# Attention and a routed expert layer on one core: unpadded sorted rows kept turned on chip, weights as the stationary operand

## The chip, the core and the metric

The kernel runs on one core of one Trainium2 chip. The metric is the time of one execution on the device, in microseconds. The kernel before took 279.0 us (median of 3 runs, 278.65 to 279.74). Engines are named as in the profile: PE (TensorE) with PEld (its weight loads), DVE (VectorE), ACT (ScalarE), POOL (GpSimd), SP (SyncE, which here only issues DMAs).

## The reference, cut to what matters

The input x is 2 x 512 x 256. An attention block comes first, then a mixture of 32 experts of which each token takes 4, and a shared expert that every token takes:

```python
x = layernorm(x + attn(x))                    # attn(x) has its own residual in it
flat = x.reshape(1024, 256)
scores = sqrt(softplus(flat @ router_w.T))
idx = top_k(scores + expert_bias, 4)          # 4 experts of 32 per token
p = scores at idx, divided by their sum
def swiglu(x, wg, wu, wd):                    # wg, wu: 128 x 256, wd: 256 x 128
    g = clip(x @ wg.T, -7, 7); u = clip(x @ wu.T, -7, 7)
    return silu(g) * u @ wd.T
out = sum over the chosen e of p[e] * swiglu(flat, expert e) + swiglu(flat, shared)
x = layernorm(x + out)
```

There are 1024 x 4 = 4096 pairs of a token and an expert. Every matrix product of the experts and of the attention's expansion is made of three matmuls on float16 parts (high x high, high x low, low x high), which is the helper `three`, line 383.

## The kernel before, in words

Everything up to the routing (attention, first layer norm, router) is the same in both kernels. While it runs, ACT and DVE split each expert's weights into float16 parts (L1046, L643), so that all 33 experts lie in `w_hi` and `w_lo` when the expert part begins.

The routing sorts the 4096 pairs by expert. Each expert's rows are padded to a whole number of tiles of 128 rows; 64 tiles hold the worst case, and all 64 are computed whatever the routing gives. `token` holds, for each of the 64 x 128 places, the token's number. `slot_i` holds, for each token and choice, the place.

A tile goes through these steps, in a software pipeline that each engine walks in its own written order:
- POOL gathers the tile's 128 rows of x1 from DRAM, one indirect DMA (L349), up to 8 tiles ahead.
- PE turns them with two float32 transposes (`turn_rows`, L497); ACT takes the high part (L1188) and DVE the low part (L884).
- PE makes gate and up with six matmuls of 256 columns (`gate_up_mm`); the turned rows are the stationary operand and the expert's weights move. DVE clips (L890), ACT takes silu (L1192), DVE multiplies (L900).
- PE turns the result h (`turn_h`, L507); ACT and DVE split it again (L1196, L895).
- PE multiplies it with the down weights, three matmuls of 256 columns (`down_mm`); ACT copies the result (L1203) and SP stores the tile in DRAM (L325).

The expert's place in `w_hi` and `w_lo` is a number that is only known at run time, so the moving operand's address comes from a register of PE's sequencer. The registers are loaded 12 at a time, once for 8 tiles (`weights_of`), and one or two register instructions compute each address. The eight tiles of the shared expert follow the 64 in the same pipeline.

At the end POOL gathers, for every token tile and choice, 128 rows of results from DRAM: 32 indirect DMAs (L360). DVE adds each times its share (`add_expert`, L991), and the second layer norm is made tile by tile and stored.

## Time and profile before

| what | value |
|---|---|
| median of 3 runs | 279.0 us (278.65 to 279.74) |
| the profiled execution | 277.9 us |
| its span, first to last instruction | 276.0 us |
| mean granted TensorE clock | 0.843 of full speed |
| busy PE / DVE / ACT / POOL | 67% / 75% / 56% / 37% of the span |
| chain that ended last, by engine | PE 45%, DVE 17%, POOL 11%, DMA 10%, issue 8%, ACT 6% |
| chain by line | PE L383 22%, POOL L360 11%, DMA of the experts' weights 6% |

Durations below come from the profiled execution (277.9 us), which has 1.9 us outside its span. An engine's rows give the time at which an instruction starts and how long it takes; a matmul's duration holds the way through the array too, so the distance from one start to the next tells what a stream of them costs, and not the duration. Register instructions of a sequencer have no rows and are not counted as busy; they show only as distance between the rows around them.

### The profile page before, as it was taken

To read this page: it belongs to the slowest core of one execution; us is meant where nothing else is said; L and a number is where in the kernel's file an instruction comes from. 1 tells how busy PE (TensorE), PEld (TensorE's weight loads), DVE (VectorE), ACT (ScalarE), POOL (GpSimd) and SP (SyncE) were. 2 spreads that over 40 slices of the span, in tenths; PEclk is the share of its full clock that TensorE was granted. 3 is DMA by queue.
4 is the path that set the end of the run, shared out by engine and by line. 5 is a ranking of instruction groups with operands and counts; after the bars stand their busy time and mean duration, and the time that the engine had idled before them with its cause. 6 is when DMAs were issued, how large, how long until landed. Compare 5 with 4: busy or idle time off the path is not lost.

```text
span 276.0 us, 5346 instructions
## 1 busy us (share of the span) xinstructions
PE 185.5 (67%) x1316; PEld 143.5 (52%) x1317; DVE 206.3 (75%) x626; ACT 154.6 (56%) x449; POOL 101.3 (37%) x102
## 2 busy tenths in 40 slices
PE   0599972999978363066899889898899979300000
PEld 0344430678967242053788879797798857100000
DVE  2896678488898888932789788787888859875662
ACT  2697667357666420312778768787777765321222
POOL 0000031000020000017777777776762017777760
PEclk9999995599997757555999999999999999955555
DMA  6846664634655600003255564452322233344441
GB/s 199 336 167 214 184 215 119 171 113 125 174 160 146 219 19 0 1 0 97 62 147 158 172 178 131 148 155 91 105 85 95 97 116 96 100 123 138 119 123 63
DMA packets 23359, 35.62 MB, mean 129 GB/s; under 512 B 4901, under 2 KB 16302, under 8 KB 23344
## 3 DMA queue, kind: packets, MB, share of 16 engines
q1 hardware_dynamic: 18736, 27.03, 30.4%
q0 software_dynamic: 4608, 8.41, 11.4%
q8 instruction: 7, 0.11, 0.2%
q14 instruction: 8, 0.07, 0.1%
HBM read 29.12 MB, written 10.49 MB: 143 GB/s over the span
## 4 chain that ended last, share of the span: by engine, by line
PE 45%; DVE 17%; POOL 11%; DMA 10%; issue 8%; ACT 6%; POOLq 1%; SPq 0%; ACTq 0%; DVEq 0%
PE bank L383 22%; POOL w_hi L360 11%; DMA w_in<-in_experts 6%; PE bank L497 5%; PE bank L453 5%; DVE w_lo L643 4%; PE bank L439 3%; PE bank L507 3%; PE bank L418 2%; PE bank L557 2%; ACT w_hi L1046 1%; DMA x_sb<-in_x 1%; DMA w_hi<-slot_rows,slot_i 1%; ACT hT L1058 1%; DMA val<-x_rows,token 1%
## 5 line engine op out<-in xcount | busy, mean ns | idle before, releaser
L349 POOL DMA_INDIRECT val<-x_rows,token x64 | 64.0, 1001 | 64.1 <-DVE token L879 42.2
L383 PE MATMUL bank<-w_hi,hT 128*128 (+1 forms) x288 | 60.4, 277 | 1.1 <-DVE hT L884 0.8
L1188 ACT ACTIVATE hT<-bank 128x256 f16<-128x256 f32 x72 | 27.5, 384 | 29.8 <-PE bank L497 28.2
L360 POOL DMA_INDIRECT w_hi<-slot_rows,slot_i x32 | 31.5, 985 | 27.5 <-DMA slot_rows<-hT 18.0
L383 PE MATMUL bank<-w_lo,hT 128*128 (+1 forms) x144 | 39.8, 276 | 0.0
L643 DVE SCALAR_TENSOR_TENSOR w_lo<-w_in,w_hi 128x768 f16<-128x768 f32 x33 | 33.3, 1022 | 7.5 <-ACT w_hi L1046 7.4
L884 DVE TENSOR_TENSOR hT<-bank,hT 128x256 f16<-128x256 f32 x72 | 30.3, 421 | 7.8 <-ACT hT L1188 7.8
L383 PE MATMUL bank<-w_hi,x_sb 128*128 (+1 forms) x144 | 35.1, 273 | 0.6 <-DVE locT L940 0.3
L1046 ACT ACTIVATE w_hi<-w_in 128x768 f16<-128x768 f32 x33 | 27.5, 836 | 9.2 <-DMA w_in<-in_experts 8.9
L890 DVE TENSOR_SCALAR x_sb<-bank 128x256 f32<-128x256 f32 x72 | 30.0, 416 | 2.3 <-PE bank L383 1.5
L383 PEld LDWEIGHTS bank<-w_hi,hT 128*128 128x128 f16 x288 | 28.6, 99 | 5.1 <-DVE hT L884 1.1
L497 PE MATMUL bank<-cst,val 128*128 128x128 f32 x128 | 25.3, 280 | 5.1 <-DMA val<-x_rows,token 5.1
L900 DVE TENSOR_TENSOR x_sb<-x_sb 128x128 f32<-128x128 f32 x72 | 21.0, 292 | 9.9 <-ACT x_sb L1192 6.8
L507 PE MATMUL bank<-cst,x_sb 128*128 128x128 f32 x72 | 20.6, 286 | 8.0 <-issue 5.3
L1203 ACT ACTIVATE hT<-bank 128x256 f32<-128x256 f32 x64 | 24.5, 384 | 1.8 <-PE bank L383 1.2
L1192 ACT ACTIVATE x_sb<-x_sb 128x128 f32<-128x128 f32 x72 | 21.8, 303 | 3.0 <-DVE x_sb L890 2.9
L895 DVE TENSOR_TENSOR x_sb<-bank,x_sb 128x128 f16<-128x128 f32 x72 | 20.5, 285 | 3.6 <-ACT x_sb L1196 3.5
L1196 ACT ACTIVATE x_sb<-bank 128x128 f16<-128x128 f32 x72 | 19.4, 269 | 3.9 <-PE bank L507 3.7
L497 PEld LDWEIGHTS bank<-cst,val 128*128 128x128 f32 x128 | 16.4, 145 | 6.6 <-issue 4.8
L383 PE MATMUL bank<-w_lo,x_sb 128*128 (+1 forms) x72 | 19.6, 273 | 0.0
L1235 ACT ACTIVATE p_sb<-gl,nt,rs 128x256 f32<-128x256 f32 x8 | 4.8, 599 | 23.6 <-DVE nt L1006 23.6
L337 POOL COPY ex_w<-sc 128x4096 f16<-128x4096 f16 x1 | 3.6, 3593 | 38.6 <-PE bank L383 38.6
(146 smaller groups left out, 375.6 us busy)
## 6 DMA issues: line engine op xcount, KB each, us to landing
w_in<-in_experts SPq DMA_DIRECT2D x33, 384.0 KB, 3.5
slot_rows<-hT SPq DMA_DIRECT2D x64, 128.0 KB
x_sb<-in_x SPq DMA_DIRECT2D x2, 512.0 KB, 4.7
x_rows<-z_sb SPq DMA_DIRECT2D x8, 128.0 KB, 3.2
val<-x_rows,token POOLq DMA_INDIRECT x64, 2.8
out<-p_sb SPq DMA_DIRECT2D x8, 128.0 KB, 2.6
cst<-in_consts SPq DMA_DIRECT2D x1, 740.5 KB, 7.6
ex_w<-in_expand SPq DMA_DIRECT2D x1, 576.0 KB, 4.9
```

Source lines behind the costliest of these rows:

```text
L349: pool.indirect_dma_start(xg[:, m % AHEAD, :], None, x1_dram.ap(), bass.IndirectOffsetOnAxis(ap=token[:, m:m + 1], axis=0), bounds_check=B ...
L360: pool.indirect_dma_start(yg[:, n, :], None, y_rows, bass.IndirectOffsetOnAxis(ap=slot_i[:, n:n + 1], axis=0)).then_inc(yg_in[t] if t < T ...
L383: mm = pe.matmul(dst, lefts[c][a_], rights[c][b_], start=(c == 0 and a_ + b_ == 0), stop=(c == n - 1 and a_ == 1))
L497: mm = pe.transpose(bank[XT[j % 2]][:, c * P:(c + 1) * P], rows[:, c * P:(c + 1) * P], ident)
L507: pe.transpose(bank[HT[j % 2]][:, 0:P], hh[:, j % 2, :], ident).then_inc(ht_done, 1)
L643: dve.scalar_tensor_tensor(out=w_lo[:, cols], in0=w_in[:, e % RING, :], scalar=UP, in1=w_hi[:, cols], op0=ALU.mult, op1=ALU.subtract).then ...
L884: dve.tensor_tensor(xT[:, j % 4, D:2 * D], bank[(2, 7)[j % 2]][:, 0:D], xT[:, j % 4, 0:D], ALU.subtract).then_inc(xt_ready, 1)
L890: dve.tensor_scalar(gu[:, j % 2, :], bank[(3, 4)[j % 2]][:, 0:2 * I], ALPHA * UP, -ALPHA * UP, ALU.min, ALU.max).then_inc(clipped, 1)
L1046: act.activation(w_hi[:, e * WE:(e + 1) * WE], w_in[:, e % RING, :], ACT.Copy, scale=UP).then_inc(whi_ready, 1)
L1188: act.activation(xT[:, j % 4, 0:D], bank[(2, 7)[j % 2]][:, 0:D], ACT.Copy).then_inc(xth_ready, 1)
L1192: act.activation(sg[:, j % 2, :], gu[:, j % 2, 0:I], ACT.Silu, scale=1.0 / UP).then_inc(silu_ready, 1)
L1203: act.activation(y_sb[:, j % 4, :], bank[j % 2][:, 0:D], ACT.Copy, scale=1.0 / (UP * UP)).then_inc(y_ready, 1)
```

## The change

The expert part is written anew; three things change in it at once.

**Rows.** The sorted rows are no longer padded: the 4096 places are 32 tiles of 128 rows. POOL gathers 32 tiles instead of 64. PE turns two at a time, and the turned rows stay on chip, in `xd`, as high and low parts for all 4096 places. An expert's rows may start anywhere in `xd`. The work goes in 64 steps of 128 rows, two to a unit. A step is a pair of numbers, an expert (`w_row`) and a first row (`r_row`); an expert with n rows has n/128 steps, rounded up, and the last one reads past its rows into the next expert's, whose own step later overwrites what was written there. All 64 steps are done, the unused ones on a pad behind the rows.

**Matmuls.** The weights are the stationary operand, read in pieces of 128 columns at an address from a register, and the rows move, 128 columns at a time, at an address from another register. Gate and up come out turned, so h needs no transpose. A unit has 24 matmuls for gate and up and 12 for down. The loops over tiles on PE, DVE and ACT are written out.

**Results.** The down product also comes out turned. ACT puts it at the step's first row in `yd` (4096 places, on chip). When a pair of tiles is final, PE turns it back (`turn_back`), DVE or ACT copies it to a ring of four, and POOL scatters the two tiles to the DRAM row of their token and choice, `home`. This begins when unit 20 of 36 is at work and goes on at one pair of tiles per unit. At the end SP loads each token tile's four results with one plain DMA of 512 KB, in place of POOL's 32 gathers.

The shared expert goes first, in four units of 256 tokens, which need no gather. Several buffers share one region now (`front`, `middle`, `rings`), and the list of tokens is made with half the number of tiles.

```diff
-SLOTS = 64
+TILES = ROWS // P
+STEPS = 64
+PAIRS = STEPS // 2
+SHARED = T // 2
+UNITS = SHARED + PAIRS
-AHEAD = 8
+AHEAD = 6
...
+        xd = front[:, 0:2 * WIDE].bitcast(F16).rearrange("p (a n) -> p a n", a=2 * DC)
+        yd = middle[:, 0:2 * WIDE].rearrange("p (c n) -> p c n", c=DC)
```

ROWS is 4096, the number of sorted rows, and LAST_SLOT below is UNITS + 4. At the end SP waits for all scatters and loads:

```diff
+            for j in range(4):
+                sp.wait_ge(homed[j], 16 * TILES // 4)
+            for t in range(T):
+                sp.dma_start(yg[:, t * K:(t + 1) * K, :], y_rows[t]).then_inc(yg_in[t], 16)
```

POOL, behind its gathers:

```diff
+            for j in range(TILES):
+                pool.wait_ge(y_odd if j // 2 % 2 else y_even, j // 4 + 1)
+                pool.indirect_dma_start(
+                    y_dram.ap(), bass.IndirectOffsetOnAxis(ap=home[:, j:j + 1], axis=0),
+                    y_sb[:, j % 4, :], None).then_inc(homed[j % 4], 16)
```

PE. BLOCK is 4 units; `step_values` loads 8 numbers of `w_row` and 8 of `r_row`, and `twos_needed(pair)` is pair + 1, at most 16:

```diff
+            def weights_of(expert, j):
+                if isinstance(expert, int):
+                    return [w[:, expert * WE + j * P:expert * WE + (j + 1) * P] for w in (w_hi, w_lo)]
+                return [w[:, bass.ds(expert + j * P, P)] for w in (w_hi, w_lo)]
...
+            def gate_up_mm(u, experts, rows):
+                if u >= 2:
+                    pe.wait_ge(clipped, u - 1)
+                n = 2 * cols_of(u) // len(experts)
+                for half in range(2):
+                    for i, expert in enumerate(experts):
+                        dst = bank[GU[u % 2]][:, (half * len(experts) + i) * n:(half * len(experts) + i + 1) * n]
+                        mm = three(dst, [weights_of(expert, 2 * c + half) for c in range(DC)], rows[i])
+                mm.then_inc(gu_done, 1)
...
+            for s in range(LAST_SLOT):
+                pair = s - SHARED
+                if s == 2:
+                    step_rows_mm()
+                    pe.wait_ge(te_loaded, 2)
+                if 0 <= pair < PAIRS and pair % BLOCK == 0:
+                    step_values(pair)
...
+                elif s < UNITS:
+                    pe.wait_ge(xt_ready, twos_needed(pair))
...
+                    gate_up_mm(s, rows_of[pair][0],
+                               [[[xd[:, part * DC + c, bass.ds(r, W)] for part in range(2)] for c in range(DC)]
+                                for r in rows_of[pair][1]])
+                for b in turned_back_in(s):
+                    turn_back(b, s)
+                for b in turned_in(s):
+                    turn_rows(b)
+                if 0 <= s - 2 < UNITS:
+                    down_mm(s - 2, rows_of[s - 2 - SHARED][0] if s - 2 >= SHARED else None)
```

DVE; `clip` and `low_rows` are both of 128 x 512, and `turned_in(s)` is the pair of tiles that unit s + 2 needs:

```diff
+            for s in range(LAST_SLOT):
...
+                if s < UNITS:
+                    clip(s)
+                for b in turned_in(s - 1):
+                    low_rows(b)
+                if 1 <= s <= UNITS:
+                    low_h_of(s - 1)
+                if s < UNITS:
+                    gate_times_up(s)
...
+                for b in turned_back_in(s):
+                    if b % 2 == 0:
+                        take_back(b)
```

How PE's instructions stand. The first piece is one tile of the kernel before, from inside its loop: L507 is `turn_h`, the rows of L383 are `gate_up_mm`. ISA and REGISTER_ALU are register instructions that PE's sequencer carries out itself.

```order
L507 MATMUL bank<-cst,x_sb 128x128 [waits hh_ready]
L501 REGISTER_ALU
L383 ISA [waits xt_ready]
L383 MATMUL bank<-w_hi,hT 128x256
L383 REGISTER_ALU
L383 MATMUL bank<-w_lo,hT 128x256
L383 MATMUL bank<-w_hi,hT 128x256
L383 ISA
L383 MATMUL bank<-w_hi,hT 128x256
L383 REGISTER_ALU
L383 MATMUL bank<-w_lo,hT 128x256
L383 MATMUL bank<-w_hi,hT 128x256
```

With the three matmuls of `down_mm` and two transposes this makes 12 matmuls and six or seven register instructions for a tile. The second piece is from `gate_up_mm` of a unit of the changed kernel (L447 is `three` there, `front` holds the turned rows, `w_hi` and `w_lo` are the stationary operand): first a product whose row address is computed too, then one that reuses it.

```order
L447 ISA
L447 MATMUL bank<-front,w_hi 128x128
L447 ISA
L447 MATMUL bank<-front,w_hi 128x128
L447 REGISTER_ALU
L447 MATMUL bank<-front,w_lo 128x128
L447 ISA
L447 MATMUL bank<-front,w_hi 128x128 x2
L447 REGISTER_ALU
L447 MATMUL bank<-front,w_lo 128x128
```

A unit has four products of the first kind and four of the second for gate and up, and four of the second for down: 16 ISA, 12 REGISTER_ALU, 36 matmuls, and four transposes. Two tiles before had 18 matmuls twice as wide, six transposes and 12 to 14 register instructions.

On POOL, before: 64 gathers, then a wait for all stores, then 32 gathers of results.

```order
L349 DMA val<-x_rows,token 128x256 [waits token_ready,x1_stored]
L349 DMA val<-x_rows,token 128x256 x7
L349 DMA val<-x_rows,token 128x256 [waits xt_done] x56
L360 DMA w_hi<-slot_rows,slot_i 128x256 [waits y_stored2,y_stored1,y_stored3,y_stored0,slots_ready]
L360 DMA w_hi<-slot_rows,slot_i 128x256 x31
```

And in the changed kernel: 32 gathers, then 32 scatters (L424), two for each pair of tiles that was turned back.

```order
L417 DMA logit_work<-x_rows,token 128x256 [waits token_ready]
L417 DMA logit_work<-x_rows,token 128x256 x5
L417 DMA logit_work<-x_rows,token 128x256 [waits xt_done] x26
L424 DMA choice_rows<-cst,home 4097x256 [waits y_even,home_ready]
L424 DMA choice_rows<-cst,home 4097x256 [waits y_even]
L424 DMA choice_rows<-cst,home 4097x256 [waits y_odd] x2
```

The scatters stand inside the loop's time, and none of POOL's work is left for after them.

## Rows read from the trace of the kernel before

**Rows 1.** The page's slices of 6.9 us: PE busy and its clock, in tenths.

```profile
PE   0599972999978363066899889898899979300000
PEclk9999995599997757555999999999999999955555
```

**Rows 2.** By stage: length, PE, PEld, DVE, ACT, POOL busy (x), clock, DMA, GB/s.

```profile
152.00:210.00 58.00, 53.87 (x480) 47.84 (x480) 48.28 (x160) 44.27 (x160) 41.71 (x42) 1.00 0.42 130
239.00:276.00 37.00, 0.00 (x0) 0.00 (x0) 21.46 (x79) 8.04 (x24) 22.18 (x23) 0.52 0.39 112
```

**Rows 3.** Timeline of PE, one tile: start us, us, engine, line, instruction [idle before].

```profile
206.07 0.28 PE L383 MATMUL bank<-w_hi,hT 128*128 x1
...
206.73 0.38 PE L497 MATMUL bank<-cst,val 128*128 128x128 f32 x2
206.95 0.27 PE L383 MATMUL bank<-w_hi,x_sb 128*128 x1
...
207.39 0.27 PE L383 MATMUL bank<-w_hi,hT 128*128 x1
```

**Rows 4.** Timeline of PE around two loads of 12 registers.

```profile
151.25 0.27 PE L383 MATMUL bank<-w_hi,x_sb 128*128 x1
152.51 0.33 PE L507 MATMUL bank<-cst,x_sb 128*128 128x128 f32 x1 [0.98 <-issue]
...
209.79 0.27 PE L383 MATMUL bank<-w_hi,x_sb 128*128 x1
210.38 0.30 PE L507 MATMUL bank<-cst,x_sb 128*128 128x128 f32 x1 [0.32 <-issue]
```

**Rows 5.** Timeline of PEld right behind the second of these loads.

```profile
210.35 0.14 PEld L507 LDWEIGHTS bank<-cst,x_sb 128*128 128x128 f32 x1 [0.57 <-DVE x_sb L900]
210.50 0.10 PEld L383 LDWEIGHTS bank<-w_hi,hT 128*128 128x128 f16 x1
210.60 0.10 PEld L383 LDWEIGHTS bank<-w_lo,hT 128*128 128x128 f16 x1
210.63 0.21 PEld L383 LDWEIGHTS bank<-w_hi,hT 128*128 128x128 f16 x2
```

**Rows 6.** Timeline of PE in the routing, matmuls without register addresses.

```profile
106.39 0.22 PE L531 MATMUL bank<-oh,sc 128*128 128x128 f16 x1
106.44 0.18 PE L533 MATMUL bank<-oh,sc 128*128 128x32 f16 x1
106.47 0.22 PE L531 MATMUL bank<-oh,sc 128*128 128x128 f16 x1
```

**Rows 7.** The page's groups on POOL: busy us, mean ns of one | idle before, releaser.

```profile
L349 POOL DMA_INDIRECT val<-x_rows,token x64 | 64.0, 1001 | 64.1 <-DVE token L879 42.2
L360 POOL DMA_INDIRECT w_hi<-slot_rows,slot_i x32 | 31.5, 985 | 27.5 <-DMA slot_rows<-hT 18.0
```

**Rows 8.** DVE work of 512 and of 256 columns: a timeline row, a group of the page.

```profile
24.50 0.69 DVE L658 TENSOR_TENSOR w_lo<-hT,w_hi 128x512 f16<-128x512 f32 x1 [0.37 <-ACT w_hi L1060]
L890 DVE TENSOR_SCALAR x_sb<-bank 128x256 f32<-128x256 f32 x72 | 30.0, 416 | 2.3 <-PE bank L383 1.5
```

**Rows 9.** The chain that ended last, its final gather: start us, us, what.

```profile
266.94 3.02 DMA w_hi<-slot_rows,slot_i
```

**Rows 10.** The page's DMA issues: KB each, median us from issue to landing.

```profile
x_sb<-in_x SPq DMA_DIRECT2D x2, 512.0 KB, 4.7
```

**Rows 11.** Timeline of DVE at the end: first adds of the first, third and last tile.

```profile
238.29 0.52 DVE L991 SCALAR_TENSOR_TENSOR gl<-w_hi,pk,locT 128x256 f32<-128x256 f32 x1
244.00 0.48 DVE L991 SCALAR_TENSOR_TENSOR gl<-w_hi,pk,locT 128x256 f32<-128x256 f32 x1
267.66 0.48 DVE L991 SCALAR_TENSOR_TENSOR gl<-w_hi,pk,locT 128x256 f32<-128x256 f32 x1
```

**Rows 12.** Timeline before the first tile: the token list, PE's first turn.

```profile
121.77 0.23 DVE L879 SCALAR_TENSOR_TENSOR token<-bank,beyond 128x64 int32<-128x64 f32 x1
126.03 0.66 PE L497 MATMUL bank<-cst,val 128*128 128x128 f32 x2 [4.55 <-DMA val<-x_rows,token]
```

## What I predicted, before the changed kernel had run

> **What bounds the kernel now.** I read the slices of the span first, then busy time by stage, then one tile on PE's timeline, then the chain at the end. The slices [rows 1] show three parts: up to slice 18 (125 us) attention and routing, which the change leaves nearly alone; then PE at 8 to 9 tenths until slice 34; then nothing on PE. In the second part PE is busy 53.87 of 58 us [rows 2]. One tile there lasts from 206.07 to 207.39, 1.32 us, and that is 12 matmuls or transposes 0.11 us apart: the six of gate and up take 0.66 (206.07 to 206.73), two transposes 0.22 [rows 3]. So PE's stream is the bound. POOL is next to it: a gather costs 1.0 us and 0.3 between two, 1.3 in all (41.71 us busy for 42 gathers in 58 us) [rows 2, 7]. 64 tiles are 84 us. In the third part POOL's 32 gathers of results, 985 ns each [rows 7], are the chain; the last lands at 269.96 [rows 9], and DVE ends the work 6 us later.
>
> **Start of the expert part.** The token list is ready at 121.77 + 0.23, PE's first turn at 126.03 [rows 12]. The changed routing has half as many tiles in one list operand and less ahead of it; I take PE free for the first shared unit at 120. A shared unit has 18 matmuls of 256 columns, 1.96 us by rows 3 and 3.9 at half clock; the clock stands at 5 tenths in slices 16 to 18 [rows 1]. Four units are 8 to 16 us; in unit 2 PE also waits for the step numbers, which DVE makes behind other work. I take 16, so pair 0 stands at 136. The gathers, there from 126, are covered.
>
> **One unit of the loop: the stream.** 36 matmuls of 128 columns and 4 transposes replace 18 of 256 and 6 transposes. Without register addresses, a matmul of 128 columns and one of 32, each with its own weight load, take 0.08 together (106.39 to 106.47), 0.05 of it the wide one [rows 6]. So the stream is 36 x 0.055 + 4 x 0.11 = 2.4 us against 2.62 for two tiles. By this alone the loop would gain 7 us.
>
> **One unit: the sequencer.** The addresses are what I think decides. Right behind a register load PE's queue is empty, and rows 5 show the sequencer's own pace: from the transpose's weight load (210.35) over one ISA to the next (210.50) 0.15; over one REGISTER_ALU (210.60) 0.10; over none (210.63) 0.03. The last row merges two loads into 0.21 us: the second, 0.10 long and behind an ISA, starts 0.11 after the first. So a weight load and matmul cost 0.11 to 0.15 behind an ISA, 0.10 behind a REGISTER_ALU, 0.03 behind neither. A tile of before had six or seven register instructions: some 0.7 to 1.0 us, hidden under 1.32 of stream. A unit now has 16 ISA, 12 REGISTER_ALU, 8 plain matmuls and 4 transposes: 16 x 0.11 to 0.15 + 12 x 0.10 + 12 x 0.03 = 3.3 to 4.0 us. That is more than the stream's 2.4, and nothing covers it, since it is PE's own queue. I take 3.5, nearer to the lower end, as the 0.15 came behind a wait.
>
> **The loads of step numbers.** Two loads of 8 registers stand ahead of every fourth unit. A load of 12 left PE idle from 209.90 to 210.38, 0.48 us, with matmuls still queued, and from 151.36 to 152.51, 1.15 us, with a branch [rows 4]. With the queue empty I take 0.9 each (bounds 0.5 and 1.15): 16 x 0.9 = 14 us (8 to 18).
> The Trainium skill, "Runtime: NRT & Kernel Launch", section "Instruction fetch mechanics", puts a register's load at about 200 ns from HBM, which would be 16 x 1.6 = 26 us; these registers come from on chip, and 12 of them in 0.48 to 1.15 us contradict it here.
>
> **Waits in the first 16 units.** A unit's gate and up need a pair of tiles whose `low_rows` stands behind `clip` of the unit before on DVE. From the end of gate and up: about 0.2 until DVE starts (a matmul's 0.27 less its 0.11 of stream, and the handover), `clip` and `low_rows` 0.69 each by the row of 512 columns [rows 8], together 1.55. PE has transposes and down meanwhile, 1.2. Rest 0.35 in 12 units, the other four have loads there: 4 us. DVE's sum for a unit, two of 512 (0.69) and two of 256 (0.42) [rows 8], is 2.2, below 3.5. POOL has two gathers or scatters per unit, 2.6, also below.
>
> **The clock.** PE streams 2.4 us in 3.95 and stands still 1.8 at each load. In slices 13 to 18 PE's busy share is 0 to 6 tenths and the clock 5 to 7 tenths [rows 1]. At half clock a unit's stream is 36 x 0.107 + 4 x 0.22 = 4.7 us. I take 5 us for stretches behind loads; bounds 0 and 32 x (4.7 - 3.5) = 38.
>
> **The end.** Behind the last down product (time E): put, turn back and copy about 2.4 us. POOL is the late one: the last four pairs of tiles are turned back within about 3 us and ask for 8 scatters, 8 x 1.3 = 10.4 us from about E - 1. I price a scatter as the gather; no row shows one (bounds 0.7 and 2.6 for one, half and twice). The last lands 2 us after its 1.0 us of issue [rows 9], E + 11. Then the first 512 KB DMA, 4.7 us [rows 10]: E + 16. Then DVE's tiles at (244.00 - 238.29) / 2 = 2.9 us, seven of them, and 276.0 - 267.66 = 8.4 for the last [rows 11]: 28.7. That assumes that the loads keep up, 512 KB in 2.9 us. So the span ends at E + 45. Before, from PE's last work (about 238) to the end there were 38 us: taking POOL's 32 gathers away uncovers DVE's own 29 us, and the scatters and loads stand ahead of it.
>
> **The sum.** 136 + 32 x 3.5 (112) + 14 + 4 + 5 = 271; two last downs with four products each, 2; so E = 273, and the span 318. With 1.9 outside the span 320, against 277.9 of the profiled execution of before; the median there was 1.1 higher, so 321. I predict 320, slower by 15%.
>
> **Rivals.**
> - The sequencer is not the bound, and the kernel is not slower (7%). Place: PE's queue in the loop. The sequencer would run ahead while the array streams, and the unit is set by POOL's 2.6 and, in the first half, by gate and up 1.3 + 1.55 = 2.9. For: before, half as many register instructions cost nothing visible [rows 3]. Against: rows 5. The time is 136 + 16 x 2.9 + 16 x 2.6 + 4 for loads + 2 + 45 + 2 = 277. It decides below (278 - 136 - 2 - 45 - 2) / 32 = 2.9 us a unit, loads included; with better clock in the shared units it reaches 268.
> - Weight loads of 128 columns are not hidden behind matmuls of 128 columns (7%). Their rows are 0.10 long [rows 5]. A unit is 36 x 0.10 + 0.44 = 4.0, and the time 320 + 32 x 0.5 = 336. Against it stands rows 6, where two loads and two matmuls take 0.08.
> This is the direction of the Trainium skill's "TensorE: Matmul & The Clock Gate", section "Back-to-back issue gap": a sustained stream of weight load and matmul at N = 128 takes about 81 ns each, not 56. By it the stream is an estimated 36 x 0.081 + 0.44 = 3.4 us a unit, and even with free registers the loop would be slower than before. Rows 6 disagree with it in a short burst; a long one is not in this trace.
> - The clock stays at half through the loop (8%): 4.7 + 0.45 a unit, 136 + 165 + 2 + 45 + 2 = 350. For: PE with gaps had half clock in slices 14 and 16 to 18. Against: slices 19 on.
>
> **Chances and range.** Forecast 78%, then 7, 7 and 8. Its own range: units of 3.1 to 3.8, loads 8 to 18, end 40 to 50, gives 297 to 335. The 80% range reaches a little beyond to either side: 288 to 338. About 0.5% is what a measurement of this kernel can tell from no change: faster by more 5%, within 2%, slower 93%.
>
> **What would show it.** In the changed trace: matmuls of the loop in uneven steps, about 0.11 behind a register instruction and 0.055 or less otherwise, gate and up lasting 2.4 us at full clock; a stop of about 1.8 us ahead of every fourth unit; half clock, if anywhere, behind the stops; POOL idle between gathers; at the end eight scatters in a row behind PE's last work. It is wrong if the steps are an even 0.055 (registers cost nothing), an even 0.08 to 0.10 (weight loads), or if a unit with its loads stays under 2.9 us.

## The result

The changed kernel takes 319.97 us (median of 4 runs, 319.73 to 321.97), the kernel before 278.82 us beside it (277.19 to 279.74). The ratio is 1.150, with an interval of 1.145 to 1.156: slower by 41 us. The profiled execution of the changed kernel took 321.97 us, its span is 320.2 us. In some groups below one execution ran longer at a lower granted clock than its fellows; medians and ratios are made without it.

The slices of the span of the changed kernel, as in [rows 1]:

```profile
PE   0699919999826355998998989798989989610000
...
PEclk9999965999965557799997989989797979955555
```

PE's loop runs at 7 to 9 tenths from 128 to 272 us: 18 slices of 8 us, where [rows 1] have 16 of 6.9. That is 34 of the 41 us, and PEclk shows dips in it that [rows 1] don't have. The stages by time (PE, PEld, DVE, ACT, POOL busy, PEclk, DMA share, GB/s), to be held against [rows 2]:

```profile
136.00:200.00 64.00, 57.67 (x567) 45.64 (x567) 29.45 (x60) 26.14 (x65) 20.92 (x23) 0.95 0.17 49
200.00:270.00 70.00, 63.58 (x636) 50.64 (x635) 28.26 (x58) 25.26 (x73) 19.59 (x20) 0.90 0.11 39
```

In the loop no engine but PE is busy half of the time. The page's groups (busy us, mean ns of one, idle time of the engine before them and what ended it):

```profile
L447 PE MATMUL bank<-front,w_hi 128*128 x512 | 77.5, 234 | 13.0 <-issue 9.6
L1016 DVE TENSOR_SCALAR rings<-bank 128x512 f32<-128x512 f32 x36 | 24.9, 692 | 80.1 <-PE bank L447 80.1
...
L424 POOL DMA_INDIRECT choice_rows<-cst,home x32 | 31.2, 976 | 70.6 <-DVE cst L1044 57.7
```

DVE waited 80.1 us for PE in front of `clip` (L1016) alone, and POOL waited for DVE and PE: in the loop the others wait for PE. What PE itself waits for stands in PE's timeline of the changed kernel, one unit behind a load of step numbers (start, duration; [idle before]):

```profile
152.56 0.35 PE L447 MATMUL bank<-front,w_hi 128*128 x2 [1.33 <-issue]
...
152.95 0.40 PE L447 MATMUL bank<-front,w_hi 128*128 x2
...
153.38 0.35 PE L447 MATMUL bank<-front,w_hi 128*128 x2
...
154.23 0.28 PE L447 MATMUL bank<-front,w_hi 128*128 x2
...
154.46 0.28 PE L447 MATMUL bank<-front,w_hi 128*128 x2
...
155.22 0.63 PE L558 MATMUL bank<-cst,logit_work 128*128 128x128 f32 x4
155.68 0.28 PE L447 MATMUL bank<-rings,w_hi 128*128 128x128 f16 x2
...
155.85 0.27 PE L447 MATMUL bank<-rings,w_hi 128*128 128x128 f16 x2
...
156.76 0.35 PE L447 MATMUL bank<-front,w_hi 128*128 x2 [0.25 <-DVE front L1009]
```

Read the starts. At 152.56, 152.95 and 153.38 begin triples of products with three register instructions: 0.39 to 0.43 us per triple (a triple is the three products of `three`). At 154.23 and 154.46 begin triples with two: 0.24. The down products from 155.68 on also have two each, but are 0.17 apart: their register work was done while the four transposes of 155.22 streamed for 0.46 us. Gate and up last 2.66 us here (152.56 to 155.22) and 2.5 to 2.7 in other units. From one unit to the next it is 4.20 here, with the wait; where nothing is waited for it is 3.95, which DVE's `clip` shows further down (250.66 to 254.61). At the front stands the stop for the load, 1.33 us of idle time, and at 156.76 the wait for `low_rows`.

The end of the changed kernel, in the chain of waits (start, duration, what ran):

```profile
274.08 0.97 POOL choice_rows L424
275.35 0.97 POOL choice_rows L424
...
285.56 2.44 DMA choice_rows<-cst,home
288.07 3.80 DMA w_hi<-choice_rows
```

PE's last down product ends at 276.7. From 274.08 on ten scatters follow one another 1.28 us apart, eight of them behind that product, the last one issued at 285.56; the first load is issued at 288.07, DVE's first addition starts at 291.97 and the work ends at 320.2.

### The profile page after: what moved, and what is told of

Same layout as the page of the kernel before. It is cut to its first block, busy times and chain, and to the rows that moved or that the text cites. A ratio compares the mean times of both kernels' runs of the same rounds, so it can differ in the third digit from the quotient of the medians.

```text
span 320.2 us, 6035 instructions
## 1 busy us (share of the span) xinstructions
PE 224.7 (70%) x1808; PEld 167.9 (52%) x1808; DVE 186.7 (58%) x484; ACT 138.5 (43%) x333; POOL 67.4 (21%) x71
## 4 chain that ended last, share of the span: by engine, by line
PE 48%; DVE 25%; DMA 12%; issue 6%; ACT 5%; POOL 2%; SPq 1%; POOLq 0%; DVEq 0%; ACTq 0%
PE bank L447 34%; DMA front<-in_experts 6%; DVE rings L1016 4%; DVE w_lo L733 4%; PE bank L517 3%; DVE middle L1118 3%; PE bank L503 3%; DVE front L1009 3%; POOL choice_rows L424 2%; PE bank L568 2%; PE bank L482 2%; DMA out<-rings 2%; DMA middle<-in_expand 2%; ACT rings L1391 1%; ACT w_hi L1173 1%
## 5 line engine op out<-in xcount | busy, mean ns | idle before, releaser
L447 PE MATMUL bank<-front,w_hi 128*128 x512 | 77.5, 234 | 13.0 <-issue 9.6
L1016 DVE TENSOR_SCALAR rings<-bank 128x512 f32<-128x512 f32 x36 | 24.9, 692 | 80.1 <-PE bank L447 80.1
L447 PEld LDWEIGHTS bank<-front,w_hi 128*128 x512 | 40.8, 100 | 34.5 <-issue 17.7
L447 PE MATMUL bank<-front,w_lo 128*128 x256 | 57.9, 228 | 0.0
L424 POOL DMA_INDIRECT choice_rows<-cst,home x32 | 31.2, 976 | 70.6 <-DVE cst L1044 57.7
L417 POOL DMA_INDIRECT logit_work<-x_rows,token x32 | 30.8, 963 | 55.8 <-PE bank L558 29.7
L733 DVE SCALAR_TENSOR_TENSOR w_lo<-front,w_hi 128x768 f16<-128x768 f32 x33 | 33.3, 1020 | 7.7 <-ACT w_hi L1173 7.5
L1173 ACT ACTIVATE w_hi<-front 128x768 f16<-128x768 f32 x33 | 27.6, 838 | 10.9 <-DMA front<-in_experts 10.9
L447 PE MATMUL bank<-rings,w_hi 128*128 128x128 f16 x256 | 29.6, 234 | 0.1
L447 PE MATMUL bank<-rings,w_lo 128*128 128x128 f16 x128 | 26.7, 231 | 0.0
L447 PEld LDWEIGHTS bank<-front,w_lo 128*128 x256 | 25.8, 101 | 1.0
L447 PEld LDWEIGHTS bank<-rings,w_hi 128*128 x256 | 21.1, 106 | 2.7 <-issue 0.9
L447 PE MATMUL bank<-w_hi 128*128 128x512 f16 (+1 forms) x36 | 14.4, 399 | 3.0 <-DVE w_lo L748 2.7
L447 PE MATMUL bank<-w_lo,w_hi 128*128 128x512 f16 (+1 forms) x36 | 14.2, 394 | 0.0
L447 PE MATMUL bank<-w_hi,w_lo 128*128 128x512 f16 (+1 forms) x36 | 14.2, 393 | 0.0
L447 PEld LDWEIGHTS bank<-rings,w_lo 128*128 x128 | 13.5, 105 | 0.2
```

Of the source, the lines that this page charges most:

```text
L417: pool.indirect_dma_start(xg[:, j % AHEAD, :], None, x1_dram.ap(), bass.IndirectOffsetOnAxis(ap=token[:, j:j + 1], axis=0)).then_inc(gath[ ...
L424: pool.indirect_dma_start(y_dram.ap(), bass.IndirectOffsetOnAxis(ap=home[:, j:j + 1], axis=0), y_sb[:, j % 4, :], None).then_inc(homed[j % ...
L447: mm = pe.matmul(dst, lefts[c][a_], rights[c][b_], start=(c == 0 and a_ + b_ == 0), stop=(c == n - 1 and a_ == 1))
L733: dve.scalar_tensor_tensor(out=w_lo[:, cols], in0=w_in[:, e % RING, :], scalar=UP, in1=w_hi[:, cols], op0=ALU.mult, op1=ALU.subtract).then ...
L1016: dve.tensor_scalar(gu[:, u % 2, 0:n], bank[GU[u % 2]][:, 0:n], ALPHA * UP, -ALPHA * UP, ALU.min, ALU.max).then_inc(clipped, 1)
L1173: act.activation(w_hi[:, e * WE:(e + 1) * WE], w_in[:, e % RING, :], ACT.Copy, scale=UP).then_inc(whi_ready, 1)
```

## The experiments

The kernel before, run beside them, took 278.3 to 279.0 us in each group of runs. My theory: PE's queue of instructions sets the loop, because a register instruction and the product behind it take about 0.12 us of the sequencer while a product of 128 columns streams in 0.055; the loads of step numbers add stops. The rivals: the weight loads or the shape of the matmuls, the clock, the waits for other engines, the end.

**Constant addresses.** Each unit takes its weights and rows from fixed places, and no step number is loaded; the number and shape of all matmuls and transfers stay.

```diff
-                    rows_of[pair + i] = (ws[2 * i:2 * i + 2], rs_[2 * i:2 * i + 2])
+                    rows_of[pair + i] = ([(2 * (pair + i) + k) // 2 for k in range(2)], [64 * (2 * (pair + i) + k) for k in range(2)])
```

> The changed kernel with constant addresses for the stationary and the moving operand of the 32 units on PE (step k takes expert k/2 and row 64k), so the 28 register instructions of a unit and the 16 register loads on PE are gone; ACT still puts its results at addresses from registers. The output is not the layer's. Theory (PE's sequencer and its register loads bound the loop): gate and up 24 x 0.055 = 1.3 us, units of 2.9 us in the first 16 (gate and up, then clip and low_rows on DVE 1.55) and 2.6 in the last 16 (POOL's two scatters): a time of about 269 us, ratio 0.96 to before, starts 0.055 to 0.06 apart, no stops every fourth unit. Rival (weight loads of 128 columns not hidden): starts 0.08 to 0.10 apart, units of 3.4 to 4.0, a time of 291 to 310 us. Rival (POOL, DVE or ACT bound the loop of the changed kernel): no change, 320 us.

Measured: 270.74 us (268.19 to 271.65), ratio 0.969 (0.962 to 0.976). The slowdown is gone, and more than it. PE's timeline of this kernel, one unit of the first half:

```profile
152.06 0.29 PE L447 MATMUL bank<-front,w_hi 128*128 128x128 f16 x2 [0.27 <-DVE front L1009]
...
152.24 0.28 PE L447 MATMUL bank<-front,w_hi 128*128 128x128 f16 x2
...
153.41 0.61 PE L558 MATMUL bank<-cst,logit_work 128*128 128x128 f32 x4
...
154.96 0.28 PE L447 MATMUL bank<-front,w_hi 128*128 128x128 f16 x2 [0.27 <-DVE front L1009]
```

A triple takes 0.17 us, 24 products 1.35 (152.06 to 153.41): 0.056 each, weight load included. So in this stream the weight loads are hidden behind products of 128 columns, and the rival that they are not falls. A unit is 2.90 us (152.06 to 154.96) and PE waits 0.27 in it for `low_rows`. PE's last down product ends at 227.1, 49.6 us before that of the changed kernel, and the whole is 49.2 us shorter. In its last part this kernel isn't held by PE alone: the scatters begin only at 193.3 and follow one another without a gap from 213.0 to 236.4, and PE waits 6.9 us in 5 times for ACT's results in front of `turn_back` (3.1 in 2 times in the changed kernel). So the 49 us are, if anything, less than what the registers and loads cost PE.

**Part of the registers.** Once only the rows' address comes from a register (8 register instructions per unit, one load per four units), once only the weights' (24, one load). The changed kernel has 28 and two loads.

```diff
+                    rows_of[pair + i] = ([(2 * (pair + i) + k) // 2 for k in range(2)], rs_[2 * i:2 * i + 2])
...
+                    rows_of[pair + i] = (ws[2 * i:2 * i + 2], [64 * (2 * (pair + i) + k) for k in range(2)])
```

> The changed kernel with constant addresses of the weights on PE and row addresses still from registers: 8 register instructions for a unit instead of 28, and one register load for four units instead of two. The output is not the layer's. Theory (sequencer): a unit needs 0.26 us for each of four products with a row address and 0.165 for the other eight, so gate and up 1.7 and the whole unit 3.3 in the first half and 3.0 in the second, loads included: about 282 us, ratio 1.01. Rival (it is having any register instruction, or the register loads, that costs, not their number): 300 us or more.

> The changed kernel with constant row addresses on PE and weight addresses still from registers: 24 register instructions for a unit instead of 28, one register load for four units instead of two. The output is not the layer's. Theory (each register instruction of PE costs 0.11 to 0.14 us where it is not covered): four less in a unit 0.5 us, a load less 0.65 for four units: 32 x 0.5 + 8 x 0.65 = 21 us, about 299 us, ratio 1.07; the products with two ISA go from 0.39 to about 0.24 us. Rival (weights from registers are no burden, moving operands from registers are): as a_const, about 270 us.

Measured: 276.95 us (274.7 to 278.7), ratio 0.993 (0.990 to 0.997), and 295.61 us (294.82 to 296.56), ratio 1.063 (1.056 to 1.069). Both are 3 to 5 us below what I expected. PE's timelines, first of the kernel with the rows' registers, then of the one with the weights':

```profile
152.14 0.22 PE L447 MATMUL bank<-front,w_lo 128*128 x1
...
152.39 0.22 PE L447 MATMUL bank<-front,w_lo 128*128 x1
...
153.22 0.22 PE L447 MATMUL bank<-front,w_lo 128*128 x1
...
153.39 0.22 PE L447 MATMUL bank<-front,w_lo 128*128 x1
```

```profile
151.80 0.22 PE L447 MATMUL bank<-front,w_lo 128*128 128x128 f16 x1
...
152.03 0.22 PE L447 MATMUL bank<-front,w_lo 128*128 128x128 f16 x1
...
154.20 0.22 PE L447 MATMUL bank<-rings,w_lo 128*128 128x128 f16 x1
...
154.37 0.22 PE L447 MATMUL bank<-rings,w_lo 128*128 128x128 f16 x1
```

In the first, the four triples with two register instructions are 0.245 apart and the ones with none 0.17. In the second every triple of gate and up has two and takes 0.24. So a triple takes 0.17 with none, 0.24 with two, 0.39 with three: two pairs of register instruction and product at 0.12, the third product rides along, or three pairs at 0.13. The down products' triples with two (154.20, 154.37) are covered, as in the changed kernel. The cost isn't proportional: over constant addresses, 8 instructions per unit and a load per four units cost 6.2 us in all, 24 and a load 24.9, 28 and two loads 49.2. Two things make the last step steep. The third register instruction of a triple adds 0.15 us where the first two together added 0.07. And the second load adds to a stop of which the first was partly covered: from one start of `clip` to the next it is some 4.0 us with the load and 3.55 without in the first half of the second kernel, 0.45 for one load, and 5.45 and 3.95 in the changed one, 1.5 for two.

**Wider steps.** Steps of 256 rows and 48 units with one step each, step numbers loaded once in eight units; some buffers move to make room, and nothing is left out. A product then streams in 0.109 us.

```diff
-W = 128
-STEPS = 64
-PAIRS = STEPS // 2
+W = 256
+STEPS = 48
+PAIRS = STEPS
```

> The changed kernel with steps of 256 rows: 48 steps, one for a unit, matmuls of 256 columns, 14 register instructions for a unit, six blocks of 8 units with two register loads each. Nothing of the computation is left out. PE's loop has 48 x 18 x 256 columns instead of 64 x 18 x 128, half as many again, but 672 register instructions instead of 896. Theory (sequencer): gate and up 2 x 0.40 + 2 x 0.33 = 1.5 us, units of 3.0 in the first 16 (wait for clip and low_rows), 2.1 in the middle 16, 2.6 (POOL) in the last 16, 9 us of loads: 133 us against 139, so a time of about 312 us, faster than the changed kernel by 2 to 3%. Rival (the number of columns that PE streams is the bound): 94 us of stream instead of 63, slower than the changed kernel, 350 us.

Measured: 311.11 us (309.28 to 312.98), ratio 1.115 (1.107 to 1.123). A unit in the second half takes 2.05 us, the stream's 18 x 0.109 plus little: the registers are covered. But 48 units of 256 rows stand where 32 did, and in the first half a unit takes 3.1 us, with waits for DVE in it, so the gain is 9 us only. PE's last work ends at 266.9 instead of 276.7, and from there to the end it is 44.2 us, as in the changed kernel.

**The wait for `low_rows`.** In the changed kernel and in the wide one, DVE makes the next tiles' low part ahead of `clip`; nothing is left out.

```diff
-                if s < UNITS:
-                    clip(s)
                 for b in turned_in(s - 1):
                     low_rows(b)
+                if s < UNITS:
+                    clip(s)
```

> The changed kernel with DVE's low_rows of the next pair placed ahead of clip of this unit; nothing is left out. In the changed kernel 12 units of the first half wait 0.25 to 0.35 us for low_rows (idle time of PE put down to DVE front L1009). My theory: these waits are real path and vanish, 12 x 0.28 = 3.4 us, so about 316.5 us against 320. First rival: clip and with it ACT's sigmoid and the product gate times up come 0.7 us later, the transposes of h then wait instead, and the time is the same within 1 us. Second rival: PE's register work for the next unit ran during the wait and has to be paid now, so less than half of it, about 1.5 us, comes back.

> The changed kernel with steps of 256 sorted rows (48 units with one step each) and with DVE's low_rows ahead of clip; nothing is left out. Wide steps alone gave 311.1 us and low_rows first alone 315.0 us, against 320. In the trace of the wide one PE's waits for low_rows come to 7.1 us and for clip 1.1 us. If the waits are path there too, 305 us; rival (ACT and DVE have less room with 48 units, so that h comes late instead): 310 or more.

Measured: 314.99 us (312.6 to 316.13), ratio 1.129 (1.124 to 1.134), against 320: the waits were path and came back, 5 us where their sum was 3.1. PE's timeline of this kernel, the start of two units, shows what comes on top:

```profile
137.08 0.27 PE L447 MATMUL bank<-front,w_hi 128*128 x2
...
137.24 0.28 PE L447 MATMUL bank<-front,w_hi 128*128 x2
...
140.16 0.28 PE L447 MATMUL bank<-front,w_hi 128*128 x2
```

Triples with three register instructions start 0.16 apart here and the unit lasts 3.08 us, where the changed kernel has 0.39 and 4.23 (138.85 to 143.08). Ahead of these two units stand down products of the shared expert, 256 columns wide and at fixed addresses. The sequencer gains a lead under them and keeps it. The changed kernel has the same down products there, but the wait for `low_rows` comes behind them, and after it the triples go at the sequencer's pace: the lead is lost. With wide steps 311.93 us (311.08 to 313.14), ratio 1.121 (1.112 to 1.129): no gain, a miss. What PE waited for in that kernel (us in total, times, longest):

```profile
PE bank L448 <- DVE front L1010: 7.6, 14, 0.9
```

The same wait was 7.1 us in 16 times with wide steps alone: putting one piece of DVE's work ahead of another did not make it shorter there. DVE's timeline of the kernel with both shows what holds `low_rows` (L1010) now:

```profile
155.11 0.69 DVE L1010 TENSOR_TENSOR front<-bank,front 128x512 f16<-128x512 f32 x1 [1.03 <-ACT front L1326]
...
158.33 0.69 DVE L1010 TENSOR_TENSOR front<-bank,front 128x512 f16<-128x512 f32 x1 [1.03 <-ACT front L1326]
```

It waits 1.03 us for ACT's high part of the same tiles, which needs PE's transposes, and these stand behind gate and up: a chain from PE over ACT and DVE back to PE that lasts 3.22 us per unit, longer than the 3.1 with wide steps alone. That the chain sets the pace is read from this trace and was not tested further.

**The kernel before without registers.** In the kernel before, PE takes the weights of fixed experts and loads no step numbers; its hardware loop stays.

```diff
-                _, es = nc.values_load_multi_w_load_instructions(
-                    te_row[0:1, bass.ds(m - back, back + count)], engines=[mybir.EngineType.PE],
...
-                return {first - back + i: parts_at(e) for i, e in enumerate(es)}
+                return {first - back + i: parts_at(i * WE) for i in range(back + count)}
```

> The kernel before, with PE's register instructions and its loads of step numbers taken out of the loop: every step takes the weights of fixed experts (0, 1, 2, ...), so the result is not the layer's, but every matmul, wait and transfer is as before. Sequencer theory: before the change a tile had six or seven register instructions (0.7 to 1.0 us) beside 1.32 us of stream, so they were free; only the stops at the loads go, six of about 1.15 and one of 0.5, 7 us, of which a part is POOL's next limit (64 gathers at 1.3 are 83 us from 126, which is 209 against PE's present end at 238, so POOL does not bound it): about 271.5 us. Rival (a register instruction always costs PE 0.11 us, hidden or not): 32 x 13 x 0.11 = 46 us less would be the wish, bounded by POOL at about 255. Rival (the loads are hidden anyway): no change, 278.

**The kernel before, its loop on PE written out.** The loads and the register instructions stay; the branch and the waits against register values go. Nothing is left out.

```diff
-            with pe.Fori(1, SLOTS // AHEAD - 1) as n:
-                ws = weights_of(0, AHEAD * n, 4, AHEAD)
-                arrived = [pe.snap(16 * n + 16), pe.snap(16 * n + 32)]
-                for j in range(AHEAD):
-                    step(AHEAD * n + j, j, SLOT_RUN, ws, arrived)
+            for n in range(1, SLOTS // AHEAD - 1):
+                ws = weights_of(AHEAD * n, AHEAD * n, 4, AHEAD)
+                for m in range(AHEAD * n, AHEAD * (n + 1)):
+                    step(m, m, SLOT_RUN, ws, {(m + 2) // AHEAD: 16 * ((m + 2) // AHEAD + 1)})
```

> The kernel before, with PE's loop over the step slots written out instead of a hardware loop, so that the branch and the semaphore waits against register values go; nothing is left out. In the trace of before, a stop of PE with load, branch and register waits is 1.15 us (151.36 to 152.51) and one without a branch is 0.48 us (209.90 to 210.38). If the branch makes the difference, 6 stops get 0.67 us shorter: 4 us less, about 274.5 us. Rival: the queue depth ahead of the load makes the difference and not the branch, then 278 as before. Second rival: eight times as much code for PE has to be fetched, with stops of its own: slower than 279.

Measured: 271.43 us (270.1 to 272.92), ratio 0.974 (0.969 to 0.980), and 273.62 us (271.49 to 274.94), ratio 0.982 (0.977 to 0.987). Taking out all register instructions and loads gives 7 us, as much as the stops at the loads: the six instructions of a tile were free. Writing the loop out gives 5 us, and this is the fastest kernel here that computes the layer, 46 us below the changed one. The summary of PE's waits between 136 and 240 us of the kernel before has this row, and neither of the two others has one with "issue":

```profile
PE bank L507 <- issue: 5.3, 7, 1.0
```

The load of 12 registers in the kernel that is written out, at the place of [rows 4]:

```profile
151.20 0.27 PE L383 MATMUL bank<-w_hi,x_sb 128*128 x1
151.56 0.30 PE L507 MATMUL bank<-cst,x_sb 128*128 128x128 f32 x1
```

From 151.20 to 151.56 it is 0.36 us where 0.11 would be usual, against 1.26 in [rows 4] at the same time. The load itself lasts 0.85 us there in the median and 1.02 before; most of it is covered, since the sequencer is ahead of the array: this load begins at 150.7, half a us before the product at 151.20 starts.
The Trainium skill, "Runtime: NRT & Kernel Launch", section "Instruction fetch mechanics", says that a taken branch stalls the engine when its target is not in the stretch of instructions already fetched. No run here shows such a stall: the kernel with constant addresses keeps the branch and has no stop at it, so here the branch by itself costs nothing that reaches the array; the branch with the load behind it did. Writing the loop out took away the branch and the waits against register values at once, and which of the two made the stop longer stays open.

**More registers in the kernel before.** To the written-out kernel four register instructions per tile are added (ten instead of six), with a register that holds 0 or 1 in the address of the left operands.

```diff
-                xs = [[xT[:, j % 4, (part * DC + c) * P:(part * DC + c + 1) * P] for part in range(2)] for c in range(DC)]
+                z, off = (w[DC + 1], 1) if len(w) > DC + 1 else (0, 0)
+                xs = [[xT[:, j % 4, bass.ds(z + max(0, (part * DC + c) * P - off), P)] for part in range(2)] for c in range(DC)]
...
+                return {first - back + i: parts_at(e) + [pe.snap(e // (WE * (E // 2)))] for i, e in enumerate(es)}
```

> The kernel before with its loop written out, as in the run before this one (273.6 us), and four more register instructions on PE's queue per tile, ten instead of six: the left operands of gate, up and down are addressed through a register that holds 0 or 1, so these products read one column off and the result is not the layer's; every matmul, wait and transfer stays. In the changed kernel and its variants a triple of products took 0.17 us without a register instruction, 0.245 with one and 0.39 with two, so 0.1 + 0.145 for each. Sequencer theory: a tile's register work was 0.3 + 6 x 0.145 = 1.2 us and hidden under 1.31 us of stream, and is now 0.3 + 10 x 0.145 = 1.75 us, with the transposes 1.8, so 0.5 us a tile uncovered, in some 62 tiles 31 us: about 304 us. Rival (only rows of 128 columns suffer, since a weight load and matmul of 256 columns always cover the register work): 274 us, no change. Rival (each instruction costs 0.11 to 0.15 whether or not something hides it): 4 x 0.13 x 64 = 33 us as well, but then the kernel with no register instruction would have been 30 us or more faster than before, and it was 6 us faster.

Measured: 282.61 us (282.02 to 284.53), ratio 1.015 (1.007 to 1.024): 9 us slower than with six, not 31. My formula of a fixed 0.1 per triple and 0.145 per instruction was wrong, and it miscounted: the triples of 0.24 and 0.39 us have two and three register instructions, not one and two. PE's timeline of this kernel:

```profile
176.52 0.27 PE L383 MATMUL bank<-w_hi,hT 128*128 x1
...
177.64 0.27 PE L383 MATMUL bank<-w_hi,x_sb 128*128 x1
178.61 0.30 PE L508 MATMUL bank<-cst,x_sb 128*128 128x128 f32 x1 [0.70 <-issue]
178.95 0.28 PE L383 MATMUL bank<-w_hi,hT 128*128 x1
179.07 0.27 PE L383 MATMUL bank<-w_lo,hT 128*128 x1
```

From 176.52 to 177.64 the products go at 0.11, the stream's own pace, with a register instruction in front of nearly each. Behind the stop, where the queue is empty, they go at 0.12 (178.95 to 179.07). So a pair of register instruction and product takes the sequencer 0.12, which a product of 256 columns (0.109) covers almost entirely. More than half of the 9 us are the stops at the loads: 0.97 us from 177.64 to 178.61, and in the summary 5.1 us in 7 times, where the kernel with six has none. Most of the rest lies in the four tiles behind each stop, some 0.4 us for the four by the starts of `clip`. With ten the sequencer is hardly ahead of the array when the load comes: the load begins at 177.5, 0.1 us before the product at 177.64 starts, where with six it was 0.5. The edit also puts 12 register instructions behind each load, one for each expert; the transpose starts within 0.1 us of the load's end, so they don't make the stop itself, and some of the time behind it may be theirs. The loads of 12 registers themselves (count, then ns: shortest, median, longest), first of the kernel with six register instructions, then of the one with ten:

```profile
L580 PEldq TENSOR_LOAD <-te_row x8: 777/852/869, 127.6 to 204.3; - x8
```

```profile
L582 PEldq TENSOR_LOAD <-te_row x8: 784/1050/1086, 128.4 to 213.6; - x8
```

Of the difference of 0.61 us 0.2 is a longer load, the rest is cover that is gone.

**The end of the kernel before.** POOL's 32 gathers of results become eight plain transfers of 512 KB by SP, as in the changed kernel, but with no scatters ahead of them.

```diff
+            for t in range(T):
+                sp.dma_start(yg[:, t * K:(t + 1) * K, :],
+                             y_dram.ap()[t * K * P:(t + 1) * K * P, :].rearrange("(k p) d -> p k d", p=P)).then_inc(yg_in[t], 16)
...
-                    pool.indirect_dma_start(
-                        yg[:, n, :], None, y_rows,
-                        bass.IndirectOffsetOnAxis(ap=slot_i[:, n:n + 1], axis=0)).then_inc(yg_in[t] if t < T - 1 else yg_last[k], 16)
```

> The kernel before, with POOL's 32 gathers of results at the end replaced by eight plain transfers of 512 KB on SP's queue, as the changed kernel has them, but without its scatters: the rows come in the order they lie in, so the result is not the layer's. My theory: POOL's 32 x 1.28 = 41 us hid DVE's 8 tiles (28 to 29 us). PE's last work ends at about 238, the first transfer lands at about 244 (results stored, then 4.7 us), then DVE 28.5: the span ends at 272.5, less 3.5 to 5 us against before, so about 274 us; if the last stores of results are in DRAM earlier than I think, 269. Rival (POOL's gathers were the only limit): the transfers move 4 MB in 8 x 2.9 = 23 us and the rest vanishes: 262 or less. Rival (nothing gained): 278.

Measured: 268.19 us (266.75 to 270.23), ratio 0.961 (0.956 to 0.966), nearer to the 269 I named as the lower case, since the transfers were done before PE was. DVE's timeline of this kernel, its rows with a wait behind 240 us:

```profile
240.83 0.42 DVE L937 SCALAR_TENSOR_TENSOR locT<-bank,z_sb 128x256 f32<-128x256 f32 x1 [0.27 <-PE bank L380]
...
264.43 0.16 DVE L995 SCALAR_TENSOR_TENSOR nt<-mv,rs 128x1 f32<-128x1 f32 x1 [0.50 <-ACT rs L1032]
```

From its last work on one of PE's products (240.83) to the end of the span (268.4) DVE waits once, for 0.50 us: 27.6 us nearly without a break. So at best 10 of the 41 us of POOL's gathers can be had by the change's new end, and the changed kernel has to put the last scatters and the loads in front of DVE's 28.

## Why the prediction came out, and what in it did not

I predicted 320 us and 320 was measured. The mechanism held, but that the number came out to the microsecond is luck: the largest term was 13 us too small, and the others together were too large by nearly as much.

- **The start.** Pair 0's gate and up began at 134.7, against 136. The token list and the four shared units cost what I took; 1.3 us of spare.
- **The unit at the sequencer.** The mechanism is the one I named, by the timelines above and by the constant addresses, but I took 3.5 us of a range of 3.3 to 4.0 and it is 3.95, outside the 3.1 to 3.8 that my own range allowed. The step that failed is the choice within the range: I leaned to the lower end because the row with 0.15 came behind a wait. That row has two register instructions in front of it, as the order of PE's instructions above shows, and I counted one. Triples with three register instructions take 0.39 to 0.40, the upper end of what my rows gave (two products at 0.11 to 0.15 and one at 0.10), and gate and up about 2.6 instead of 2.4. I also counted the down products' register work as uncovered, and it is covered by the transposes ahead of them; what I had not counted is some 0.2 us from the end of one unit to the next's first product. Without loads and waits the units of the loop take 3.90 us in the mean, so in 32 units this is 13 us too little.
- **The loads.** 1.5 us for two, against 1.8, and the first pair of loads lies ahead of 134.7: 10.5 us in the loop instead of 14. Each load of 8 registers has a duration of about 0.59 us in the trace.
- **The waits in the first half.** PE waited for `low_rows` 3.1 us in 11 times, and the experiment gave back 5.0, with the lead that the waits had cost; predicted 4.
- **The clock.** It falls to half in six of the eight blocks of four units, for 3.4 us each, behind the stop at the loads, as I said, but it costs next to nothing, against 5. At half clock much of the stream is slower than the sequencer, so the sequencer gets ahead, and when the clock is back the products go at the stream's pace for a while. PE's timeline of the changed kernel at such a place:

```profile
259.23 0.42 PE L447 MATMUL bank<-front,w_hi 128*128 x2
...
259.55 0.42 PE L447 MATMUL bank<-front,w_hi 128*128 x2
...
262.00 0.28 PE L447 MATMUL bank<-front,w_hi 128*128 x2
...
262.17 0.28 PE L447 MATMUL bank<-front,w_hi 128*128 x2
```

From 259.23 a triple takes 0.32, half clock, where the sequencer needs 0.24 for its two register instructions; from 262.00 a triple takes 0.17, although it has three. Two stretches of four units, each from one start of `clip` to another and with one stop at the loads in it (length, busy times, clock, DMA):

```profile
149.95:167.92 17.97, 15.80 (x161) 12.15 (x161) 7.83 (x16) 8.02 (x20) 7.56 (x8) 1.00 0.21 61
167.92:185.90 17.98, 16.21 (x162) 13.24 (x162) 7.83 (x17) 8.02 (x20) 7.57 (x8) 0.91 0.22 61
```

The clock stays up in the first and falls in the second, and they last the same. In the second half, in a stretch where PE waits for nothing but the loads, DVE's starts of `clip` are:

```profile
250.66 0.69 DVE L1016 TENSOR_SCALAR rings<-bank 128x512 f32<-128x512 f32 x1 [2.35 <-PE bank L447]
254.61 0.69 DVE L1016 TENSOR_SCALAR rings<-bank 128x512 f32<-128x512 f32 x1 [1.75 <-PE bank L447]
260.44 0.69 DVE L1016 TENSOR_SCALAR rings<-bank 128x512 f32<-128x512 f32 x1 [4.23 <-PE bank L447]
264.07 0.69 DVE L1016 TENSOR_SCALAR rings<-bank 128x512 f32<-128x512 f32 x1 [1.43 <-PE bank L447]
```

A plain interval is 3.95 us; the one that holds the stop and the fall is 5.83 and the next 3.63, together 9.46; two plain ones and 1.5 for the loads are 9.4.
- **The end of PE's work.** 276.7 against 273, from the terms above: 142.0 us behind the start of pair 0, where the sum had 137. The profiled execution is also 2.0 us longer than the median, so its terms add up to 322 and not to 320.
- **The end.** 43.5 us behind PE's last product, against 45: eight scatters at 1.28 us in a row behind it as forecast, the price of a gather (976 ns of issue and 0.3 between two); the first load lands 3.8 after its issue (I took 4.7), though the later ones queue behind each other (8.4 in the median); DVE 28.2 against 28.7. That DVE's work was hidden under POOL's gathers before is shown by the experiment on the end.
- **The range.** With the terms' own bounds I stated 297 to 335 us; added up they give 296 to 339, so the upper end of 338 did not reach beyond them.

Of the rivals, the one with a free sequencer gave 2.9 us for a unit in the first half, which is just what constant addresses measure; its condition, that register instructions cost nothing, is what failed. The weight-load rival (336) falls with the same experiment. The rival with half clock through the loop (350) falls with the granted clock of its two stages, 0.95 and 0.90.
The Trainium skill, "TensorE: Matmul & The Clock Gate", section "Back-to-back issue gap", gives about 81 ns for each pair of weight load and matmul of 128 columns in a sustained stream. Here 24 in a row take 56 ns each, in unit after unit, so the measurement decides against it for this stream.

Why the third register instruction of a triple adds 0.15 us and the first two together 0.07 I read as pairs of 0.12 to 0.13 with a product that rides along free behind two of them; no run took it apart further, so it stays a reading.

## What to carry to other kernels

Count the instructions of PE's sequencer against the columns that it streams: here, by my reading, a register instruction and its product took 0.12 us, nearly free behind products of 256 columns (0.109) and twice the time of one of 128 (0.056), so that weights read in pieces of 128 columns at run-time addresses made the sequencer the bound. Removing the last engine's work from the end only uncovers what ran beside it, so price the engine behind it first. Where a hardware loop begins with a load of registers, try it written out: 5 us here for no other change.

## What I had not expected

- What a register load costs is not its length (about 0.6 us for 8 registers, 0.85 to 1.05 for 12), but what the sequencer's lead leaves of it: a load of 12 left 0.36 us between two matmuls with six register instructions per tile, 0.97 with ten, and 1.26 with six and the loop's branch ahead; two loads of 8 left 1.5 in the changed kernel.
- Half clock can be free: where the sequencer is the bound, a stretch of 3.4 us at half clock cost nothing over four units.
- A wait can cost more than it lasts where the sequencer has a lead: waits of 3.1 us in all were worth 5 here.
- The cost of register instructions sets in late and then steeply: 8 per unit with a load 6 us in all, 24 with a load 25 us, 28 with a second load 49 us.
